# Moving the scan's state copy from VectorE to ScalarE in a four-layer Mamba kernel

### What does this kernel compute?

```python
# x: (2, 8192, 1024); 4 layers, D_INNER 2048, D_STATE 16, DT_RANK 64, D_CONV 4
for i in range(4):
    h = _rms(x, norm_w[i])
    xi, z = split(einsum('bld,ed->ble', h, W_in[i]))
    xc = _silu(causal_conv(xi, conv_w[i]) + conv_b[i])
    delta, Bm, Cm = split(einsum('bld,ed->ble', xc, W_x[i]), [64, 80])
    delta = softplus(einsum('blr,dr->bld', delta, W_dt[i]) + b_dt[i])
    A = -exp(A_log[i])
    deltaA = exp(delta[..., None] * A)
    BX = (delta * xc)[..., None] * Bm[:, :, None, :]
    _, hs = associative_scan(combine, (deltaA, BX), axis=1)   # h_t = dA_t*h_(t-1) + BX_t
    y = einsum('bldn,bln->bld', hs, Cm) + D[i] * xc
    x = x + einsum('bld,ed->ble', y * _silu(z), W_out[i])
# then: x = layernorm(x0 + x); x = layernorm(x + int8_quantized_linear(x))
```

### What does the change do?

VectorE's copy of the scan's last column into `states` is taken out. ScalarE makes the same copy two iterations later, ahead of that iteration's exponential; the last ones of a layer are made at the end of p2, and the next layer's clearing of `states` waits for them.

```diff
+    st_flush_A = [0]
     for li in range(layers):
-        sch.emit("V", lambda e: e.memset(states[:], 0.0))
+        sch.emit("V", lambda e: e.memset(states[:], 0.0),
+                 waits=([("A", st_flush_A[0])] if st_flush_A[0] else []))
...
+        pend_st = {}
...
+                    if it - 2 in pend_st:
+                        phv, psidx, psv = pend_st.pop(it - 2)
+                        sch.emit("A", lambda e, phv=phv, psidx=psidx:
+                                 e.activation(out=states[:, psidx:psidx + 1],
+                                              in_=phv[:, Lp - 1:Lp], func=AF.Copy),
+                                 waits=[("V", psv)], inc=1)
                     w3 = [("A", sp_A)] if n == 0 else []
...
                     sch.emit("V", lambda e, d=hv, a=dav, b=bxv, sidx=sidx:
                              e.tensor_tensor_scan(d, a, b, states[:, sidx:sidx + 1], ALU.mult, ALU.add),
-                             waits=[("A", exp_A)])
-                    sch.emit("V", lambda e, d=hv, sidx=sidx:
-                             e.tensor_copy(states[:, sidx:sidx + 1], d[:, Lp - 1:Lp]))
+                             waits=[("A", exp_A)], inc=1)
+                    pend_st[it] = (hv, sidx, sch.now("V"))
...
+        for it_p in sorted(pend_st):
+            phv, psidx, psv = pend_st[it_p]
+            sch.emit("A", lambda e, phv=phv, psidx=psidx:
+                     e.activation(out=states[:, psidx:psidx + 1],
+                                  in_=phv[:, Lp - 1:Lp], func=AF.Copy),
+                     waits=[("V", psv)], inc=1)
+        pend_st.clear()
+        st_flush_A[0] = sch.now("A")
         psbc_prev[0] = rep_evacA[-1]
```

### What did one profiled run look like?

One profiled execution on the slowest core, in us unless ns is written; L12 is line 12 of the kernel. 1 busy time (PEld: TensorE's weight loads), 2 busy tenths in 40 slices (PEclk: granted clock), 3 DMA queues, 4 the chain that ended last, 5 costly groups with the idle time before them and its releaser, 6 DMA issues.

```text
span 57927.6 us, 316674 instructions; the slowest of 8 cores (57801.3 to 57927.6 us)
## 1 busy us (share of the span) xinstructions
PE 19506.9 (34%) x48125; PEld 5343.9 (9%) x49088; DVE 40357.8 (70%) x45351; ACT 17303.1 (30%) x20009; POOL 1733.5 (3%) x3204
## 2 busy tenths in 40 slices
PE   3333333324333333324333333332433333332422
PEld 1000000001000000001100000000100000000111
DVE  5777777872877777773577777787277777777334
ACT  3333333321333333331333333332133333333011
POOL 0000000000000000000000000000000000000000
PEclk7555555656666655556655555565655655555655
DMA  2111111114111110003211111011411111100311
GB/s 76 32 32 32 31 32 31 33 34 146 35 34 35 34 34 31 30 19 121 76 32 32 32 31 32 31 34 36 145 34 35 34 34 34 32 30 19 121 36 36
DMA packets 1321346, 2577.20 MB, mean 44 GB/s; under 512 B 159792, under 2 KB 494256, under 8 KB 1319088
## 3 DMA queue, kind: packets, MB, share of 16 engines
q1 hardware_dynamic: 1059248, 1795.38, 10.5%
q0 software_dynamic: 223232, 704.85, 3.2%
q10 hardware_dynamic: 36864, 56.65, 0.3%
HBM read 1794.99 MB, written 761.27 MB: 44 GB/s over the span
## 4 chain that ended last, share of the span: by engine, by line
DVE 58%; PE 19%; ACT 9%; issue 8%; DMA 3%; DVEq 2%; SPq 2%; ACTq 0%; POOL 0%; POOLq 0%
DVE arena_b L661 27%; DVE arena_b L669 8%; PE ps_bc L390 8%; DVE arena_b L658 7%; DVE arena_f L432 4%; PE ps_y L684 4%; PE ps_mm L773 3%; DVE states L664 2%; ACT arena_b L557 2%; PE ps_bc L549 2%; DVEq L1014 2%; DMA wowin<-WOUTB 1%; ACT arena_f L650 1%; DVE arena_b L469 1%; DVE arena_f L360 1%
## 5 line engine op out<-in xcount | busy, mean ns | idle before, releaser
L661 DVE TENSOR_TENSOR_SCAN arena_b<-arena_f,states,arena_b 128x1024 bf16<-128x1024 f32 x8192 | 19253.8, 2350 | 3796.4 <-ACT arena_f L650 2974.9
L684 PE MATMUL ps_y<-arena_b,ident 128*128 128x512 bf16 x15965 | 7536.0, 569 | 32600.0 <-DVE arena_b L669 32527.5
L650 ACT ACTIVATE arena_f<-arena_f,A_sb 128x1024 f32<-128x1024 f32 x8192 | 9405.4, 1148 | 12462.4 <-DVE arena_b L669 12023.1
L390 PE MATMUL ps_bc<-arena_b,wwin 128*128 128x512 bf16 x16036 | 6629.4, 584 | 266.9 <-DVE arena_b L469 112.9
L669 DVE TENSOR_TENSOR arena_b<-arena_b 128x1024 bf16<-128x1024 bf16 x8192 | 5674.7, 693 | 915.8 <-DVE states L664 80.2
L658 DVE TENSOR_TENSOR arena_b<-arena_b 128x1024 bf16<-128x1024 bf16 x8192 | 5670.8, 692 | 876.6 <-DVE arena_b L669 17.4
L684 PEld LDWEIGHTS ps_y<-arena_b,ident 128*128 128x128 bf16 x16384 | 1158.1, 103 | 38745.4 <-issue 38743.3
L410 ACT ACTIVATE arena_f<-ps_bc 128x512 f32<-128x512 f32 x1024 | 612.1, 598 | 8966.1 <-DVE arena_f L403 3409.0
L390 PEld LDWEIGHTS ps_bc<-arena_b,wwin 128*128 128x128 bf16 x16384 | 2293.5, 140 | 4662.4 <-issue 4523.6
L780 DVE TENSOR_TENSOR arena_f<-arena_f,ps_mm 128x512 f32<-128x512 f32 x512 | 352.1, 688 | 3312.8 <-PE ps_mm L773 3312.8
L773 PE MATMUL ps_mm<-arena_b,wowin 128*128 128x512 bf16 x8028 | 2130.9, 429 | 1541.7 <-DMA wowin<-WOUTB 1514.4
(11 more groups left out here) (98 smaller groups left out, 13727.8 us busy)
## 6 DMA issues: line engine op xcount, KB each, us to landing
wwin<-WINB SPq DMA_DIRECT2D x2048, 256.0 KB, 2.7
XCb<-arena_f POOLq DMA_DIRECT2D x1024, 256.0 KB, 2.3
arena_f<-XCb SPq DMA_DIRECT2D x512, 512.0 KB, 4.1
wowin<-WOUTB SPq DMA_DIRECT2D x512, 512.0 KB, 3.8
arena_f<-xA SPq DMA_DIRECT2D x896, 256.0 KB, 5.1
SZb<-arena_b POOLq DMA_DIRECT2D x1024, 128.0 KB, 2.0
arena_b<-SZb SPq DMA_DIRECT2D x512, 256.0 KB, 4.5
YGb<-arena_b POOLq DMA_DIRECT2D x512, 256.0 KB, 5.2
```

The costliest lines, as they stand in the source:

```text
L390: e.matmul(psel[:, 0:Ts], wv[:, kc * 128:(kc + 1) * 128], hrms[:, kc * Ts:(kc + 1) * Ts], start=(kc == 0), stop=(kc == KC - 1)),
L650: e.activation(out=d, in_=s_, func=AF.Exp, scale=A_sb[:, dc * NS + n:dc * NS + n + 1]),
L661: e.tensor_tensor_scan(d, a, b, states[:, sidx:sidx + 1], ALU.mult, ALU.add),
L684: e.matmul(ps_y[:, hb * 512:(hb + 1) * 512], ident[:], d[:, hb * 512:(hb + 1) * 512], start=(n == 0), stop=(n == NS - 1)),
```

### How long did it take before?

| what | value |
|---|---|
| median of 3 runs | 57929.46 us (57918.8 to 57935.9) |
| profiled execution, its own time | 57929.14 us |
| its span, slowest core | 57927.6 us |
| spans of the eight cores | 57801.3 to 57927.6 us |
| DVE busy | 40357.8 us, 70% |
| PE busy | 19506.9 us, 34% |
| ACT busy | 17303.1 us, 30% |
| chain that ended last | DVE 58%, PE 19%, ACT 9%, issue 8%, DMA 3% |

### Faster or slower?

The edit saved 2.7% of the run time.

The changed kernel takes 56,363.5 us (median of 8 runs, 56,349.8 to 56,405.4) against 57,933.5 us (57,918.8 to 57,950.9): a ratio of 0.9731, 95% interval 0.972 to 0.9741, or 1,570 us less. A forecast of 56,500 us with 56,150 to 56,950 us holds it.

The account below looks back on a forecast made before the run. VectorE's back-to-back scan-loop instructions were taken as what the end waits for; (8,192 - 1,792 - 512) x 0.25 = 1,470 us saved, less perhaps 50 us at group boundaries, gave 56,500 us, range 56,150 to 56,950.

Parts of the forecast that it names:

- the copies of the odd iterations after which an input-projection piece is fed in: Scan loop, 28 overlapped panels x 64 pieces: 1,792 copies run in the shadow of TensorE and ScalarE and give nothing.
- the first channel group of each panel: 512 iterations where the scan waits for ScalarE's exponential: the copy enters that chain as it leaves VectorE's, net nothing.
- a flush 0.2 to 0.3 us: The state copy on ScalarE, estimated from 0.63 us for 512 and about 1.15 us for 1,024 elements, gaps 0.09 us.
- the flush fits into ScalarE's slack: Outside first groups: behind the gate chain the exponential ends about 0.6 us before its scan, so a flush still fits.
- the forecast's strongest way to a slower time: ScalarE's in-order flush delays every awaited exponential by 0.3 us in 8,192 iterations: about 58,340 us; slower given 0.02.
- the ten groups with pieces: Channel groups fed input-projection pieces: 96 copies of 0.25 us count per panel, a gain of 24.0 us.
- The allowance of 50 us for group boundaries: Perhaps 50 us taken off the 1,470 us gain at the boundaries between channel groups.
- an even copy always counts in full: In iteration pairs with a piece, the waiting chain starts at the even multiply, so even copies count 0.25 us each.

### Why was the prediction right?

The main cause: 8,192 copies of one column left VectorE, each 0.15 us and a gap of 0.10 us, and where the end waits for VectorE's own instructions, it came 0.25 us sooner for each. The last five channel groups of a panel, into which no pieces of the next panel are fed, fell from 373.2 to 352.7 us, 0.256 us for each of 80 copies. It was worth 1,570 us (57,933.5 to 56,363.5) and not 8,192 x 0.25 = 2,050 us, because in two places the end waits for other engines: a copy taken out was worth 0.17 us on the mean in the ten groups of a panel with such pieces, and 0.02 us in the first group.

- The prediction took out the copies of the odd iterations after which an input-projection piece is fed in, as running in the shadow of TensorE and ScalarE. Right on the mean: with those 1,792 copies alone back on VectorE the kernel took 0.9735 of the time before, against 0.9731 without, and the ten groups that hold them kept their length (996.7 and 996.6 us). With the even copies of the same pairs back instead, just as many, it took 0.9797, 354 us more than with the odd ones.
- It took the first channel group of each panel to give nothing, since the flush, the same copy on ScalarE, enters the chain there as VectorE's leaves it. Right on the sum, though not in every iteration: the group went from 174.0 to 173.7 us. In the traces 14 of its 16 scans wait for the exponential, 448 of the 507 waits that the prediction put there, and 2,861 of their 2,975 us. Those 14 iterations went from 10.70 to 10.73 us each; with no copy on either engine they took 10.44, so a copy cost 0.26 us there and a flush 0.29. In the other two the copy's 0.25 to 0.29 us was saved, and the two effects nearly cancel.
- It gave a flush 0.2 to 0.3 us, worked out from exponentials of two sizes. Right: the trace has 0.204 us, and 0.30 us from its start to the start of the exponential behind it. With no copy on either engine the first group took 169.8 us, 3.9 us less. The Trainium skill (ScalarE: Activation LUTs, What ACT_TABLE_LOAD costs) gives 186 ns and 0.833 ns per element for an activation with immediate scale and bias, by estimate 187 ns for one element. The trace is 17 ns above that. The Trainium skill says in the same section that back-to-back activations overlap by about 93 ns. Here, where each waits for the one before it, the trace has a gap of 0.09 to 0.10 us instead.
- It held that elsewhere the flush fits into ScalarE's slack. Right: with no flush at all the groups behind the first kept their length (996.5 and 352.7 us), and the scan waited for its exponential 515 times after the change, 507 before. So the forecast's strongest way to a slower time, a flush that delays every exponential, did not happen.
- The term that was too small is that of the ten groups with pieces. By 96 copies of 0.25 us they were to gain 24.0 us a panel and gained 26.8 (27.3 over all 28 panels and eight cores, from which the rest of this point is taken); 26.8 makes, over 28 panels, 78 us of the 137 by which 56,500 us was too high. The allowance of 50 us for group boundaries was not needed. The excess lies with the convolution pieces: a group of eight went from 115.9 to 113.1 us, 2.8 us where eight copies make 2.0, and one of five convolution and three gate pieces from 110.2 to 106.8, 3.4 us where it had 2.0. There TensorE's work on a piece became shorter too, which the prediction does not have: from its start to VectorE's convolution 5.45 us before and 5.38 after in the first kind of group, 5.63 and 5.37 in the second, with the same instructions. Part of that was offset: the two groups in which the pieces of a span begin gained 2.0 to 2.1 us where 13 copies would make 3.25, for a reason that was not traced. So that the sum of the ten groups came this close is in part luck.
- What the runs corrected is the claim that an even copy always counts in full. With gate pieces it does on the mean (0.25 us each). With convolution pieces the even copy back alone costs 1.0 us for eight, 0.12 us each: VectorE loses its 0.26 us, but TensorE, starting later, finished a piece 0.18 us faster on the mean (3.83 against 4.01 us) and the convolution began 0.14 us sooner behind TensorE's start. The granted clock accounts for it: over 1,652 such pieces in each trace it was 0.553 instead of 0.527, and time times clock is 2.12 us in both.

### What carries over to other kernels?

An instruction moved off the busiest engine is worth its duration and its gap only in the stretches where that engine's own instructions are the chain, that is, what the end waits for. Sort its executions by the wait that ends last in each stretch, and count only those. Take the price over whole groups: by position in a panel, one and the same copy cost between nothing (-0.06) and 0.67 us in groups of eight gate pieces, and 0.25 us on the mean. On the engine that receives it, the instruction stands ahead of whatever was emitted behind it; where that next instruction ends a chain, the small copy costs time there (0.29 us in each of the 14 iterations of a first group whose scan waits for the exponential). Emitting it behind the critical instruction may avoid that; no run tried it.

### What did the runs show of the hardware?

TensorE's clock can absorb part of a late start. In one piece of the input projection, behind 7.67 us of idling, ten bf16 matmuls took 4.11 us at a granted clock of 0.51, nearly all at the lower of TensorE's two levels (1.2 GHz). In the same piece of the kernel with VectorE's copy put back ahead of them, they started behind 7.93 us, took 3.84 us at 0.55 and ended at the same place in the cycle (11.78 and 11.77 us behind the work before). Over 1,652 such stretches in each kernel the mean is 4.01 us at 0.527 and 3.83 us at 0.553, and time times clock is 2.12 us in both, within 0.01 in nine of ten. By these clocks, about 0.1 us of the first stretch and 0.4 us of the second ran at the upper level (2.4 GHz), so the rise came sooner after the start in the second. The Trainium skill (TensorE: Matmul & The Clock Gate, Part 1: The HAM clock gate) says that the activity monitor's window is free-running and does not reset when a kernel starts. The two stretches agree with a rise that is not tied to the start of the work, though no run isolates it.
